# A graph layer's message stage: another order of work on TensorE and ScalarE

**Profiler page.** One profiled execution on the slowest core, in us unless ns is written; L12 is line 12 of the kernel. 1 busy time (PEld: TensorE's weight loads), 2 busy tenths in 40 slices (PEclk: granted clock), 3 DMA queues, 4 the chain that ended last, 5 costly groups with the idle time before them and its releaser, 6 DMA issues.

```text
span 1443.3 us, 34020 instructions
## 1 busy us (share of the span) xinstructions
PE 1105.7 (77%) x11188; PEld 684.5 (47%) x11188; DVE 1046.6 (73%) x2639; ACT 817.8 (57%) x1429; POOL 948.1 (66%) x960
## 2 busy tenths in 40 slices
PE   4997107888888889888898208888888888887885
PEld 1343003444444444444444106666666666665663
DVE  9877904777777777777777647776777767777776
ACT  1775004444455555554555027877777877777773
POOL 4000677766677777776777767777777777777772
PEclk9999999888999999999999559999999999999998
DMA  7600084545455555555554111111111111111110
GB/s 249 111 1 1 13 187 100 104 88 91 94 106 101 102 104 100 106 103 98 106 102 79 24 20 13 13 13 12 13 13 13 13 12 13 13 13 12 13 13 15
DMA packets 213534, 86.57 MB, mean 60 GB/s; under 512 B 188386, under 2 KB 204013, under 8 KB 213318
## 3 DMA queue, kind: packets, MB, share of 16 engines
q0 software_dynamic: 36912, 45.90, 18.9%
q1 hardware_dynamic: 176203, 39.49, 13.7%
q10 hardware_dynamic: 386, 0.83, 0.2%
HBM read 67.01 MB, written 19.13 MB: 60 GB/s over the span
## 4 chain that ended last, share of the span: by engine, by line
POOL 37%; PE 21%; DVE 20%; issue 18%; DMA 1%; DVEq 1%; ACT 0%; ACTq 0%; POOLq 0%; SPq 0%
POOL gx L649 30%; PE ps L777 8%; DVE sumT L1234 3%; DVE yT L1212 3%; PE ps L785 3%; PE ps L767 3%; DVE z L1207 3%; DVE yr L1218 2%; DVE prod L1223 2%; POOL fill_tab L608 2%; POOL arena L640 2%; POOL arena L635 2%; DVE arena L1131 2%; POOL arena L614 2%; PE ps L761 2%
## 5 line engine op out<-in xcount | busy, mean ns | idle before, releaser
L852 PE MATMUL ps<-arena 128*128 128x272 bf16 (+2 forms) x3744 | 475.7, 286 | 147.0 <-DVE arena L1332 146.9
L649 POOL DMA_INDIRECT gx<-x_tab,idx_dst x416 | 433.3, 1041 | 140.3 <-issue 132.1
L625 POOL DMA_INDIRECT gx<-src_tab,sidx x416 | 397.3, 955 | 164.5 <-issue 102.6
L852 PEld LDWEIGHTS ps<-arena 128*128 128x128 bf16 x3744 | 355.8, 98 | 267.5 <-DVE arena L1332 183.0
L1332 DVE TENSOR_TENSOR arena<-arena 128x1020 bf16<-128x1020 bf16 x416 | 284.5, 685 | 0.0
L1207 DVE TENSOR_TENSOR z<-ps,xsT 128x512 f32<-128x512 f32 x416 | 275.1, 682 | 12.1 <-issue 8.2
L955 ACT ACTIVATE arena<-iota_k,arena 128x384 bf16<-128x384 f32 x416 | 230.1, 600 | 3.7 <-PE ps L852 3.6
L958 ACT ACTIVATE arena<-arena,ones 128x1536 bf16<-128x1536 bf16 x104 | 163.9, 1576 | 3.4
L1349 DVE TENSOR_TENSOR arena<-gx,w_all 128x136 f32<-128x136 f32 x104 | 31.3, 301 | 157.6 <-DMA gx<-x_tab,idx_dst 157.6
L777 PE MATMUL ps<-z,base_w 128*32 128x128 f32 x3328 | 131.9, 307 | 4.5 <-DVE z L1207 0.9
L761 PE MATMUL ps<-compT,rep 48*128 48x512 bf16 x416 | 133.5, 403 | 0.0
(11 more groups left out here) (242 smaller groups left out, 1366.7 us busy)
## 6 DMA issues: line engine op xcount, KB each, us to landing
types_b<-type_tab SPq DMA_DIRECT2D x104, 86.0 KB
fill_tab<-arena SPq DMA_DIRECT2D x8, 832.0 KB, 9.4
gx<-src_tab,sidx POOLq DMA_INDIRECT x416
fill<-fill_tab SPq DMA_DIRECT2D x104, 64.0 KB, 2.1
scan_tab<-sum_rows SPq DMA_DIRECT2D x104, 64.0 KB
gx<-x_tab,idx_dst POOLq DMA_INDIRECT x416
keep_all<-keep_tab SPq DMA_DIRECT2D x4, 768.0 KB, 18.4
src_tab<-x_sb SPq DMA_DIRECT2D x4, 400.0 KB, 10.2
```

The lines of the kernel that those rows point to most:

```text
L625: g.indirect_dma_start(gx[b][:, c % STREAMS, :], None, src_tab, bass.IndirectOffsetOnAxis(sidx[:, c:c + 1], 0)).then_inc(gathered[b], 16)
L649: g.indirect_dma_start(g1[b][:, c % GC, :], None, x1_tab, bass.IndirectOffsetOnAxis(idx_dst[:, c:c + 1], 0)).then_inc(gathered1[b], 16)
L852: m = te.matmul(sums[h], row_hot[b][:, j, h * P:(h + 1) * P], spread[b][:, j, a, 0:cols], start=False, stop=True, skip_group_check=True)
```

**Starting point.**

| what | before |
|---|---|
| time, median of three | 1449.58 us |
| the profiled execution: its own time, its span | 1445.35 us, 1443.3 us |
| mean granted TensorE clock | 0.944 |
| TensorE busy | 1105.7 us (77%) |
| VectorE busy | 1046.6 us (73%) |
| ScalarE busy | 817.8 us (57%) |
| GpSimd busy | 948.1 us (66%) |

**Reference program.**

```python
x, y = h[src], h[dst]
c = w_comp[etype]                                   # 16 coefficients for each edge
xb = jnp.einsum('ei,bio->ebo', x, weight)
msg = jnp.einsum('eb,ebo->eo', c, xb)
x_hat = x @ A1_w.T + A1_b
y_hat = y @ A2_w.T + A2_b + rel_emb[etype]
a = jnp.tanh(jax.nn.relu(jnp.sum(x_hat * y_hat, axis=-1) / scale))
nei = jax.ops.segment_sum(a[:, None] * msg, dst, num_segments=N)
# + curr, relu; then layernorm(x + layer 0)
# layer 1: segment_sum(weights[:, None] * (u[col] - u[row]), row), layernorm
```

**Change tried.** The order inside the slot of TensorE and of ScalarE becomes another, and with it four waits. On TensorE the messages of group t-1 and the second pair of repeats of group t stand ahead of the score of group t and the turning of x of group t+1; the score waits for the weighing of group t-1, and the turning back waits for the tanh of group t. On ScalarE the copy of the composition and the one-hot of the types stand ahead of the tanh. VectorE's order stays as it is.

```diff
--- before.py
+++ after.py
@@ -763,15 +763,13 @@
 
             def sum_score(t, b, half):
                 pe.wait_ge(prod_ready, t + 1)
-                need(pe, sums_copied, t - 2)
+                need(pe, val_ready, t)
                 te.matmul(score_ps, block_ones[:, :], prod[b][:, :], start=True, stop=True).then_inc(score_ready, 1)
 
-            def messages(t, b, half, scored):
+            def messages(t, b, half):
                 pe.wait_ge(z_ready, KT * (t + 1))
-                if scored:
-                    pe.wait_ge(att_ready, t + 2)
-                else:
-                    pe.wait_ge(sums_copied, t - 1)
+                pe.wait_ge(att_ready, t + 1)
+                need(pe, sums_copied, t - 1)
                 for k in range(KT):
                     for j in range(STREAMS):
                         m = te.matmul(msg_ps[j * D:(j + 1) * D, :], base_w[:, k, :], z[b][:, k, j * P:(j + 1) * P],
@@ -808,9 +806,11 @@
                 te.matmul(comp_ps[0:3 * NB, :], comp_p[:, :, :].rearrange("r a c -> r (a c)"), type_hot[b][:, :],
                           start=True, stop=True).then_inc(comp_ready, 1)
 
-            def turn_back(t, b, half, weighed):
+            def turn_back(t, b, half, scored, weighed):
                 pe.wait_ge(sum_ready, t + 1)
-                if weighed:
+                if scored:
+                    pe.wait_ge(att_ready, t + 3)
+                elif weighed:
                     pe.wait_ge(val_ready, t + 2)
                 else:
                     pe.wait_ge(sums_copied, t)
@@ -821,20 +821,18 @@
                     repeat_comp(*it(0), 0)
                 if has(1):
                     look_up_comp(*it(1))
+                if has(-1):
+                    messages(*it(-1))
                 if has(0):
+                    repeat_comp(*it(0), 1)
                     sum_score(*it(0))
                 if has(1):
                     turn_x(*it(1, 4))
-                if has(-1):
-                    messages(*it(-1), has(0))
-                if has(0):
-                    repeat_comp(*it(0), 1)
-                if has(1):
                     turn_p1(*it(1, 4))
                     turn_fill(*it(1))
                     look_up_rel(*it(1))
                 if has(-2):
-                    turn_back(*it(-2), has(-1))
+                    turn_back(*it(-2), has(0), has(-1))
 
             slots(pe, slot, -1, GROUPS + 2)
 
@@ -921,13 +919,14 @@
                 sc.activation(sum_rows[b][:, :], back_ps, ACT.Copy).then_inc(sums_copied, 1)
 
             def slot(it, has):
+                if has(1):
+                    copy_comp(*it(1))
+                if has(2):
+                    type_one_hot(*it(2))
                 if has(0):
                     attention(*it(0))
                 if has(1):
-                    copy_comp(*it(1))
                     copy_xs(*it(1))
-                if has(2):
-                    type_one_hot(*it(2))
                 if has(-2):
                     copy_sums(*it(-2))
```

**Estimate beforehand.** TensorE's own 5.9 us a slot was to bound stage 1, about 6.1 us with seams instead of 6.68; 0.58 us over some 98 of 104 slots is 57 us, so 1449.6 - 57 gives 1393 us, range 1368 to 1425.

**After the run.** Slower: a run takes 2.5% more time than it did.

The changed kernel is slower: 1489.01 us (median of six, 1477.49 to 1674.42) against 1446.70 us, a ratio of 1.0254 with a 95% interval of 1.0221 to 1.0286. The ratios of this study leave out executions that lie far above the fastest of their kernel, here two of six, of 1540 and 1674 us; here they belong to the finding, and the profiled execution is one of them, with 1540.39 us. In all comparisons of this study the kernel before stayed between 1441 and 1463 us.

What follows compares the result with a forecast made beforehand.

Steps and rivals of the forecast that it cites:

- The messages need not wait for the score, and the score finds its product done: Stage 1 loop: messages run during VectorE's y side, removing most of the score's 51.6 us wait over 92 slots.
- I had allowed 0.15: Stage 1 slot: 0.15 us left for the score's wait for the weighing (0.29 us), mostly covered, and other seams.
- A slot of the kernel before takes 6.68 us, and 0.58 us of it can go: Stage 1: slot falls from 6.68 to about 6.1 us; 0.58 us over some 98 slots saves 57 us.
- idle 0.77 us: TensorE in stage 1: about 0.77 us of each slot idle, 0.56 us of it the score's wait for VectorE's product.
- TensorE's clock was 0.97 in a stretch of the kernel before: TensorE in stage 1: clock already 0.97, so little was to be had there.
- The way to a slower kernel that I named: Stage 1: denser TensorE granted clock of say 0.85, its 5.9 us become 6.7, about 1465 us; slower given 0.05.
- GpSimd's gathers take 4.8 us a slot and fit under TensorE's: Stage 1: a group's gathers take 4.8 us of GpSimd, fitting under TensorE's 5.9 us a slot.

**Why the prediction was wrong.**

The prediction was 1393 us, and the changed kernel took 1489.01 us, against 1446.70 us for the kernel before. The main cause of the slowdown is TensorE's clock. In stage 1 the changed kernel spends long spells at half clock, where a slot takes 7.76 us, while the kernel before comes back to the full clock within one to four slots. In the profiled execution 52 of 103 slots took 7 us or more, in a second trace (a run of 1674.08 us) 102, in the kernel before 3. Where both run at the full clock the change gains: 4.75 us a slot against 5.12. That it is the clock, and not the new waits, shows inside single traces, where order and waits are the same in every slot: with one burst of 32 matmuls put between two slots, slots took 7.8 us in front of it, with 1.03 us for a pair of repeats, and 4.6 us behind it, with 0.60 us. From the trace with all 104 slots at half clock (span 1672.2 us) and 7.76 - 4.75 = 3.01 us for each slot at full clock, a run of 1489 us (span 1487.2) had about 61 slots at the full clock and 43 at half, and 76 would be needed to break even; this is an estimate, as the traces at hand are of other runs.

Point by point:

- The messages need not wait for the score, and the score finds its product done: right. The score's idle time fell from 51.6 to 16.2 us in the same stretch and was for the weighing, which I had named; at the full clock a typical one is 0.17 us, and I had allowed 0.15.
- A slot of the kernel before takes 6.68 us, and 0.58 us of it can go: wrong, and a misreading of the profile. The slot that I had picked was one that lay half under the low clock: its messages took 1.94 us and its second repeats 1.01 us, at the full clock they take 1.08 and 0.60. The mean was 5.49 us (565.7 us over 103), and an undisturbed slot 5.12. The one figure for TensorE's load, 53.04 of 60 us, was then divided by the wrong number of slots, so idle 0.77 us was really 0.64, TensorE's own work 4.85 us and not 5.9, and VectorE's 4.3 us and not 5.2. The gain per slot at the full clock came to 0.37 us, not 0.58.
- TensorE's clock was 0.97 in a stretch of the kernel before, so the sum left it as it was: this is the step that failed, and turned the sign. I took the clock as a given of the stage. It is an outcome of the order of the work: with the same work in the slot, six orders on TensorE had between 3 and 102 of 103 slots at 7 us or more.
- The way to a slower kernel that I named, a denser TensorE with less clock, pointed at the right cause and near the right time (1465 us), but I gave it 0.05 of the chances, and its ground was only half right. Density alone is not it. The kernel with the turning of x put right in front of the messages is as dense at the full clock (4.70 us a slot, TensorE busy 59.20 of 60 us) and took 1423.16 us, 1.7% less than the kernel before. The changed kernel with its second repeats put back behind the turning of x (1601.83 us) is less dense than the kernel before (5.5 to 6.0 us a slot at the full clock) and had 53 slots of 7 us and more. A part for density stays open: the first of the two had 13 such slots, the kernel before 3.
- GpSimd's gathers take 4.8 us a slot and fit under TensorE's: wrong at the full clock, and hidden in the changed kernel by its slow slots. GpSimd starts a gather every 1.25 us, which is 5.0 us for a group's four, while a slot takes 4.70 to 4.75 us. In the kernel of 1423.16 us the last gather for stage 1 started at 756.7 us, 19.7 us earlier than in the kernel before, and the span was shorter by about as much (21.3 us). 416 gathers from 216.2 us on at 1.25 us each would end at about 735 us, and with the rest as it was the kernel would take about 1401 us. This is an estimate, and by it the predicted 1393 us was out of reach with a full clock too.

Which part of the order did it: with TensorE's part of the change alone the kernel took 1475.57 us and began with 24 slots at half clock, so it is not ScalarE's part. With the turning of x put back in front of the messages, and all else of the change kept, it took 1423.16 us and had 13 slots of 7 us and more. Moving only the second repeats in the kernel before changed nothing (1444.77 us, ratio 0.9974). So the parting of turning and messages is what made the clock slow to return in the changed kernel. That the clock returned right behind messages and turning in three traces fits with it, but why this pair lifts it was not shown. Nor does it explain all: two orders that both have messages, 0.57 us of waiting, score and turning in a row took 1735.48 us with no slot at the full clock, and 1601.83 us with about half of them.

**What to carry to other kernels.**

The order of instructions on TensorE can decide its clock, even where TensorE is never idle: after a reordering compare the length of one known matmul at several places of the stage before the waits are read. Take the length of a loop's turn as a mean over many turns, and not from one that a timeline happens to show. Where a kernel's runs spread far more than those of the kernel before, look for a clock that stays at half, and try other orders of the same work; here one line moved turned 2.5% slower into 1.7% faster. And when one engine's turn gets shorter, compare it with the start-to-start time of the others' work: here GpSimd's 5.0 us a group was the next limit.

**What the runs showed of the hardware.**

- TensorE stayed at half clock for 799 us in one run while busy for 58.84 to 60.00 us of each 60 us. Being busy in the profile's sense did not bring the clock back.
- Both levels persist: the changed kernel ran about 50 slots in a row at either, with one change between them, and 103 at half in another run.
- The full clock came back during 32 matmuls of 340 columns in a row (5.54 us): the pair of repeats took 1.03 us before them and 0.60 us right behind them. It fell again at about 721 us. In one other kernel it came back in the same slot without them.
- With two added matmuls of 512 columns a slot the clock stayed at half for all of stage 1 in the trace, and the four runs were alike (1759.52 to 1761.53 us), 272 us over the changed kernel's 1489.01, of which the two matmuls themselves are 0.85 us a slot, 88 us.
- Behind all three waits of TensorE for a gather that lasted over 1.4 us (1.44, 1.54 and 1.86 us, in two kernels) the clock fell from full to half within 2 us. Of the shorter ones, 0.51 to 1.00 us, in three kernels, two were followed by a fall and nine were not.
- The record of the granted clock said 1.00 in whole stages in which every pair of matmuls took its half-clock 1.03 us: four traces did so in the first 24 slots, and two of them to the end of stage 1.
